# A fused LayerNorm, attention and feed-forward kernel: the head goes tile by tile, a key projection and the folds change place

**Trace summary.** One profiled execution on the slowest core, in us unless ns is written; L12 is line 12 of the kernel. 1 busy time (PEld: TensorE's weight loads), 2 busy tenths in 40 slices (PEclk: granted clock), 3 DMA queues, 4 the chain that ended last, 5 costly groups with the idle time before them and its releaser, 6 DMA issues.

```text
span 728.2 us, 21958 instructions; the slowest of 8 cores (725.1 to 728.2 us)
## 1 busy us (share of the span) xinstructions
PE 681.6 (94%) x9112; PEld 432.3 (59%) x9112; DVE 264.4 (36%) x590; ACT 599.4 (82%) x600; POOL 125.3 (17%) x169
## 2 busy tenths in 40 slices
PE   1699999999999999999999999999999989999996
PEld 0465676667666765676667656665676555444443
DVE  4724322332223322322332233224322343556663
ACT  2566999999999999999999989999999899444443
POOL 5871000000000002000000000012010121366654
PEclk9999999999999999999999999999999999999999
DMA  8959700111010004610110000032024000334332
GB/s 229 283 72 166 135 9 3 16 16 16 4 16 2 2 3 69 107 17 2 17 22 12 16 2 3 2 88 88 2 41 80 1 3 2 109 124 155 134 116 116
DMA packets 13344, 41.87 MB, mean 57 GB/s; under 512 B 1600, under 2 KB 1728, under 8 KB 13248
## 3 DMA queue, kind: packets, MB, share of 16 engines
q0 software_dynamic: 5904, 15.21, 13.7%
q1 hardware_dynamic: 7056, 25.17, 10.4%
q10 hardware_dynamic: 288, 0.10, 0.1%
HBM read 46.76 MB, written 8.39 MB: 76 GB/s over the span
## 4 chain that ended last, share of the span: by engine, by line
PE 86%; DVE 4%; issue 3%; DMA 3%; ACT 3%; POOL 0%; DVEq 0%; SPq 0%; ACTq 0%; POOLq 0%
PE sc L370 18%; PE pv L398 16%; PE fl L217 14%; PE fl L256 8%; PE sc L521 5%; PE fl L343 4%; PE fl L326 4%; PE sc L464 4%; PE fl L464 3%; ACT P L382 2%; DMA aoT<-x 2%; PE fl L422 2%; PE sc L217 1%; DMA wv<-wqkv 1%; PE pv L521 1%
## 5 line engine op out<-in xcount | busy, mean ns | idle before, releaser
L382 ACT ACTIVATE P<-sc,cb 128x1024 bf16<-128x1024 f32 x512 | 528.3, 1114 | 36.4 <-PE sc L370 24.4
L398 PEld LDWEIGHTS pv<-v,P 128*128 128x128 bf16 x4096 | 157.7, 97 | 44.1 <-issue 17.2
L398 PE MATMUL pv<-v,P 128*128 128x65 bf16 x4096 | 173.5, 193 | 5.4 <-DVE ao L414 2.6
L370 PE MATMUL sc<-qT,kT 64*128 64x256 bf16 x2048 | 157.5, 272 | 1.8 <-ACT P L382 1.8
L370 PEld LDWEIGHTS sc<-qT,kT 64*128 64x128 bf16 x2048 | 78.5, 94 | 42.8 <-issue 25.2
L532 ACT ACTIVATE S<-S 128x512 f32<-128x512 f32 x32 | 20.1, 629 | 58.2 <-DVE S L528 58.2
L256 PE MATMUL fl<-wv,S 128*128 128x128 bf16 x960 | 63.6, 219 | 1.8 <-DVE aoT L429 0.4
L256 PEld LDWEIGHTS fl<-wv,S 128*128 128x128 bf16 x960 | 54.1, 98 | 12.4 <-issue 12.2
L217 PE MATMUL fl<-S,wq 128*128 128x512 bf16 x224 | 57.8, 380 | 0.5
L217 PE MATMUL fl<-S,wk 128*128 128x512 bf16 x208 | 53.5, 380 | 3.1 <-DVE ao L414 1.3
L268 DVE CAST v<-fl 128x512 bf16<-128x512 f32 x29 | 20.0, 691 | 78.8 <-PE fl L256 78.8
(11 more groups left out here) (128 smaller groups left out, 555.8 us busy)
## 6 DMA issues: line engine op xcount, KB each, us to landing
xs<-x SPq DMA_DIRECT2D x22, 512.0 KB, 6.0
out<-S SPq DMA_DIRECT2D x15, 512.0 KB, 2.9
aoT<-x SPq DMA_DIRECT2D x8, 512.0 KB, 12.7
wk<-wqkv POOLq DMA_DIRECT2D x8, 256.0 KB, 9.0
wq<-wqkv POOLq DMA_DIRECT2D x8, 256.0 KB, 4.9
wv<-wqkv POOLq DMA_DIRECT2D x8, 256.0 KB, 5.9
bufA<-w1t POOLq DMA_DIRECT2D x4, 512.0 KB, 14.3
bufB<-w POOLq DMA_DIRECT2D x4, 512.0 KB, 25.0
```

The costliest lines, as they stand in the source:

```text
L370: ins = TE.matmul(sc[s][:, 512 * h + QC * i:512 * h + QC * (i + 1)], kT[p % 2][64 * h:64 * (h + 1), 128 * m:128 * (m + 1)], qT[p % 2][64 * ...
L382: exp_in[t] = s_se.inc(SE.activation(P[t % NPB][:], sc[s][:], AF.Exp, bias=cb[p % 2][:], scale=0.125))
L398: ins = TE.matmul(bank[PV0][:, col:col + 65], P[t % NPB][:, off:off + 128], v[p % 2][:, VW * (2 * m + h):VW * (2 * m + h) + 65], start=(u ...
```

**Timings so far.**

| | before |
|---|---|
| median of 3 runs | 728.6 us (728.41 to 823.76) |
| profiled execution, its own time | 729.96 us |
| span of the slowest core in it | 728.2 us |
| TensorE busy (matmul) | 681.6 us, 94% |
| ScalarE busy | 599.4 us, 82% |
| VectorE busy | 264.4 us, 36% |
| GpSimd busy | 125.3 us, 17% |
| chain that ended last | TensorE 86%, VectorE 4%, issue 3%, DMA 3%, ScalarE 3% |

**Computes.**

```python
h  = layernorm(x)                        # x: 8 x 2048 x 1024, f32; mean and variance over 1024
q, k, v = h @ Wq, h @ Wk, h @ Wv         # 16 heads of 64
attn = softmax(q @ k.T * 0.125)          # per head, 2048 x 2048
x = x + (h + (attn @ v) @ Wp)            # seq_preln: residual around (h + attention)
h2 = layernorm(x)
x = x + tanh(((h2 @ W1) @ W2) @ W3 + bias)
```

**Patch.** The LayerNorm of the head goes by single tiles in place of pairs: `ln1_tile` does statistics, power and normalisation of one tile. The mean is negated on VectorE into `ngm`, and the normalisation is `(x + ngm) * rs` in place of `x * rs + nm`; only each fourth tile, which ScalarE normalises, still has its `nm` taken on GpSimd, and all others get it later in one operation on VectorE. The last tile is normalised on VectorE. The head's loop goes by groups with a new order of projections and transposes; the first key weights are asked for when the first tile has landed, and those of the second pair after tile 7 instead of after tile 11. Three groups of the second pair's keys are projected in the head in place of two (before: after the loop; now: two inside the loop, one behind it). Squares of pair 0 move into the loop, and half of the first values' last group moves ahead of the first guard. The other work of the first pair has one key unit less and one folding unit more; the sixth pair has one folding unit less; the unit that stood first in the fourth pair is now the last of the third.

```diff
-        mhalf = sb("mhalf", 2, F32)
+        mhalf = sb("mhalf", 1, F32)
...
+        ngm = sb("ngm", NT, F32)
...
-        w_in = {(1, 0): load_slice(1, 0)}
+        w_in = {}
...
 
         xn1 = [xn[i] if i < NXN else P[i - NXN] for i in range(2 * NXN)]
 
-        def ln1_stats(t):
+        def ln1_tile(t):
+
             need(VE, x_in[t])
             st = st6[t % 4]
             for h in range(2):
                 m = s_ve.inc(VE.bn_stats(st[:, 6 * h:6 * (h + 1)], x_tile[t][:, 512 * h:512 * (h + 1)]))
             need(VE, m)
-            return s_ve.inc(VE.bn_aggr(mv[:, 2 * t:2 * t + 2], st[:]))
-
-        def ln1_power(t, n, m):
-
-            var = mv[:, 2 * t:2 * (t + n)].rearrange("p (t c) -> p t c", c=2)[:, :, 1]
+            m = s_ve.inc(VE.bn_aggr(mv[:, 2 * t:2 * t + 2], st[:]))
             need(VE, m)
-            m = s_ve.inc(VE.tensor_scalar(ve[:, t:t + n], var, EPS, None, ALU.add))
+            s_ve.inc(VE.tensor_scalar(ngm[:, t:t + 1], mv[:, 2 * t:2 * t + 1], -1.0, None, ALU.mult))
+            m = s_ve.inc(VE.tensor_scalar(ve[:, t:t + 1], mv[:, 2 * t + 1:2 * t + 2], EPS, None, ALU.add))
             need(GP, m, gp_ones)
-            m = s_gp.inc(GP.tensor_tensor(rs[:, t:t + n], ve[:, t:t + n], mhalf[:, 0:n], ALU.pow))
-            need(GP, m)
+            m = s_gp.inc(GP.tensor_tensor(rs[:, t:t + 1], ve[:, t:t + 1], mhalf[:, 0:1], ALU.pow))
+            if t % 4 == 0:
+                need(GP, m)
+                nm_in[t] = s_gp.inc(GP.tensor_tensor(nm[:, t:t + 1], ngm[:, t:t + 1], rs[:, t:t + 1], ALU.mult))
+                return
+            eng, sem = (VE, s_ve) if t == NT - 1 else (GP, s_gp)
+            need(eng, m, t1_mm.get(t - 2 * NXN))
+            xn_in[t] = sem.inc(eng.tensor_scalar(xn1[t % (2 * NXN)][:], x_tile[t], ngm[:, t:t + 1],
+                                                 rs[:, t:t + 1], ALU.add, ALU.mult))
 
         nm_in = {}
-
-        def ln1_gp(t):
-            nm_in[t] = m = s_gp.inc(GP.tensor_scalar(nm[:, t:t + 1], mv[:, 2 * t:2 * t + 1], rs[:, t:t + 1],
-                                                     -1.0, ALU.mult, ALU.mult))
-            if t % 4 != 0:
-                need(GP, m, t1_mm.get(t - 2 * NXN))
-                xn_in[t] = s_gp.inc(GP.tensor_scalar(xn1[t % (2 * NXN)][:], x_tile[t], rs[:, t:t + 1],
-                                                     nm[:, t:t + 1], ALU.mult, ALU.add))
 
         def ln1_se(t):
             need(SE, nm_in[t], t1_mm.get(t - 2 * NXN))
             xn_in[t] = s_se.inc(SE.activation(xn1[t % (2 * NXN)][:], x_tile[t], AF.Identity,
                                               bias=nm[:, t:t + 1], scale=rs[:, t:t + 1]))
-
-        def ln1_pair(j):
-
-            if j == 0:
-                ln1_power(0, 1, ln1_stats(0))
-                ln1_gp(0)
-                ln1_power(1, 1, ln1_stats(1))
-                ln1_gp(1)
-                return
-            ln1_stats(2 * j)
-            ln1_power(2 * j, 2, ln1_stats(2 * j + 1))
-            ln1_gp(2 * j)
-            ln1_gp(2 * j + 1)
 
         def ln1_turn(t, eng, sem):
             b = next_bank()
...
             bank_free[b] = sem.inc(SE.copy(dst, src) if eng is SE else VE.tensor_copy(dst, src))
             S_in[t // 4].append(bank_free[b])
 
-        def first_proj(n, g):
-
-            b = next_bank()
-            run(v_mms(0, g, b) if n == 2 else proj_mms(n, 0, g, b))
+        def first_proj(n, p, g):
+
+            b = next_bank()
+            run(v_mms(p, g, b) if n == 2 else proj_mms(n, p, g, b))
             return b
 
-        for j in range(NT // 2 + 1):
-            g = j // 2 - 1
-            if j < NT // 2:
-                ln1_pair(j)
-            if j == 0:
+
+
+        need(GP, x_in[0])
+        w_in[(1, 0)] = load_slice(1, 0)
+        for t in range(4):
+            ln1_tile(t)
+            if t == 0:
+                ln1_se(0)
+            if t == 1:
                 w_in[(0, 0)] = load_slice(0, 0)
-            if j == 1:
-                w_in[(2, 0)] = load_slice(2, 0)
-            if j == 5:
+            ln1_turn(t, SE, s_se)
+        w_in[(2, 0)] = load_slice(2, 0)
+        for g in range(NT // 4 - 1):
+            t0 = 4 * g + 4
+            ln1_tile(t0)
+            ln1_tile(t0 + 1)
+            ln1_se(t0)
+            bk = first_proj(1, 0, g)
+            bq = first_proj(0, 0, g)
+            evict_qk(1, 0, g, bk, SE, s_se)
+            ln1_turn(t0, SE, s_se)
+            evict_qk(0, 0, g, bq, SE, s_se)
+            ln1_turn(t0 + 1, SE, s_se)
+            ln1_tile(t0 + 2)
+            ln1_tile(t0 + 3)
+            if g == 0:
                 w_in[(1, 1)] = load_slice(1, 1)
-            if j % 2 and g >= 0:
-                evict_qk(0, 0, g, held[0], SE, s_se)
-            if j > 0:
-                ln1_turn(2 * j - 2, SE, s_se)
-                last = (VE, s_ve) if 2 * j == NT else (SE, s_se)
-                ln1_turn(2 * j - 1, *last)
-            if j < NT // 2 and j % 2 == 0:
-                ln1_se(2 * j)
-            if g >= 0 and j < NT // 2:
-                if j % 2 == 0:
-                    held = {1: first_proj(1, g), 0: first_proj(0, g)}
-                    evict_qk(1, 0, g, held[1], SE, s_se)
-                else:
-                    held[2] = first_proj(2, g)
-                    evict_v(0, g, held[2], SE, s_se)
-
-
-        run(unit_k(1, 0, squared=False))
-        b = first_proj(1, 3)
+                ln1_turn(6, SE, s_se)
+                ln1_turn(7, SE, s_se)
+                evict_v(0, 0, first_proj(2, 0, 0), SE, s_se)
+            elif g == 1:
+                bv = first_proj(2, 0, 1)
+                ln1_turn(10, SE, s_se)
+                evict_v(0, 1, bv, SE, s_se)
+                ln1_turn(11, SE, s_se)
+                evict_qk(1, 1, 0, first_proj(1, 1, 0), SE, s_se)
+            else:
+                for h in range(3):
+                    square(1, 0, h)
+                    square(0, 0, h)
+                ln1_turn(14, SE, s_se)
+                bv = first_proj(2, 0, 2)
+                ln1_turn(15, VE, s_ve)
+                evict_v(0, 2, bv, SE, s_se)
+                evict_qk(1, 1, 1, first_proj(1, 1, 1), SE, s_se)
+
+
+        b = first_proj(1, 0, 3)
         evict_qk(1, 0, 3, b, VE, s_ve)
-        for g in range(3):
-            square(1, 0, g)
-            square(0, 0, g)
         square(1, 0, 3)
-        b = first_proj(0, 3)
+        b = first_proj(0, 0, 3)
         evict_qk(0, 0, 3, b, SE, s_se)
         square(0, 0, 3)
-        ring["banks"] = [4, 5, 6, 7]
+        evict_qk(1, 1, 2, first_proj(1, 1, 2), SE, s_se)
+        ring["banks"] = [7, 4, 5, 6]
         ring["i"] = 0
-        run(unit_k(1, 1, squared=False))
+        b = next_bank()
+        values = v_mms(0, 3, b)
+        for _ in range(8):
+            next(values)
         guard1(0, next_bank())()
         for t in range(BATCH):
             emit_qk(t)
         guard2(0, next_bank())()
-        b = next_bank()
-        values = v_mms(0, 3, b)
-        for _ in range(16):
+        for _ in range(8):
             next(values)
         guard3(0, next_bank())()
         run(values)
         evict_v(0, 3, b, VE, s_ve)
-        for g in range(2):
+        for g in range(3):
             square(1, 1, g)
         need(GP, x_in[NT - 1])
         for n in (0, 2):
...
-        need(VE, xn_in[NT - 2], xn_in[NT - 1])
+        need(VE, xn_in[NT - 4], xn_in[NT - 2])
+        s_ve.inc(VE.tensor_mul(nm[:], ngm[:], rs[:]))
...
-        N_FOLD = [7, 4, 4, 4, 4, 5, 4]
+        N_FOLD = [8, 4, 4, 4, 4, 4, 4]
...
             mine = [folds.popleft() for _ in range(N_FOLD[p])]
-            if p == 3:
-                units.append(mine.pop(0)())
-            for g in range(2 if p == 0 else 0, 4):
+            for g in range(3 if p == 0 else 0, 4):
                 units.append(unit_k(p + 1, g))
```

**Effect.** Run time stayed within half a per cent, down by 0.49%.

The changed kernel takes 725.26 us (median of 5 runs, 724.59 to 725.81) against 728.89 us for the kernel before on the same chip: ratio 0.9951, 95% interval 0.9936 to 0.9965, so 3.6 us faster. That lies inside the predicted range and 2.7 us above the predicted 722.6 us. A few executions, such as the one of 823.76 us of the kernel before, ran 20 to 100 us longer with a lower clock on half of the cores; all ratios here, and the means over several executions, leave them out.

A forecast was written before the change was run, and what follows sets the result against it. It took the head as bound by a chain of LayerNorm, transpose, copy and projection, and the rest by TensorE. 728.6 - 4.2 (head) - 1.8 (pair 5) = 722.6 us, range 718.5 to 728.0.

The forecast's parts named there:

- the 6.0 us forecast: Whole kernel: 4.2 us from the head plus 1.8 us from the sixteen-group pair 5, taking 728.6 to 722.6 us.
- The head: 4.2 us forecast: Up to the first exponential: column of squares from 58.28 to near 54 us, the first exponential 4.2 us sooner with it.
- the first projection 2.5 us sooner: Head: each tile's power and normalisation following its own statistics start the first projection, at 23.64 us, some 2.5 us sooner.
- two stops of 1.76 us: Head: other TensorE work between a group's last transpose and its keys saves about 3.5 us of these copy waits.
- the extra projection: Head: the third group of pair 1's keys enters, eight matmuls, costing 1.8 us.
- a risk: Head: first key weights asked for only after tile 0 could delay last tiles and first projection by 2 to 3 us.
- The folding: 1.8 us forecast: Pair 5, counted from 0, goes from seventeen to sixteen groups; with TensorE full there, 1.8 us goes.
- TensorE is continuously fed afterwards, so this reaches the end: After the head: TensorE does not stop, so the 4.2 us won at the first exponential shortens the whole kernel.
- The rival: Head: changed weight loads delay last tiles and first projection by 2 to 3 us each; about 730 us, no chance given.

**Why the prediction was right, and which terms were mis-sized.**

**The cause of the 3.6 us.** TensorE reaches the first exponential earlier: at 56.1 us in place of 61.3 us on the mean core (the mean over the eight cores). The eight pairs of heads gave only 0.5 us more, since TensorE stood 1.8 us longer for its own instructions (2.42 us of stops in place of 0.58 on the mean core). With the loads of W3 and Wp cut to almost nothing in both kernels, the distance between them was 5.6 us, near the 6.0 us forecast, and it was made up as forecast: 4.2 us in the head and 2.0 in the pairs, where 4.2 and 1.8 were expected.

**The head: 4.2 us forecast, 4.2 to 5.2 measured, from other parts.** The 5.2 us come from the profiles of the two kernels, the 4.2 us from those with the loads of W3 and Wp cut in both, which leaves the head as it is. The forecast had the first projection 2.5 us sooner; it was 4.0 (23.0 to 19.0 us), and 3.7 in the other two profiles. It had 3.5 us saved from two stops of 1.76 us behind copies of transposed tiles; on the slowest core these two still took 1.8 us, so 1.7 were saved (the 4.8 us that it names for all such stops include one of 1.25 us in front of the first projection itself). And it charged 1.8 us for the extra projection, which was paid. One term was too small and another too large by about as much, so that the total came out near the forecast is in part luck. What the sum missed is the rule behind it: from the first projection on, TensorE works almost without a stop. From there to the column of squares it took 35.0 us before and 34.2 after, one projection more included, and 33.3 us when 128 waits at the front of TensorE's queue delayed the first projection by 8.5 us. So the start of the first projection sets the end of the head, and the last tile does not: its statistics begin at 37.9 us before and at 38.1 us in the changed kernel, whose head ends 5 us sooner. Asking for the first key weights after the first tile has landed was put down in the forecast as a risk; it is 1.3 to 2.4 us of the gain. With that undone alone the changed kernel took 727.7 us in place of 725.3, and with that done alone the kernel before went from 729.1 to 727.8 us; the mean core moved by 1.6 us both times. How the rest divides between the pacing by single tiles and the new order of the projections no run shows.

**The folding: 1.8 us forecast, 1.0 to 2.0 measured, but not from a unit's price.** The forecast took TensorE as full and a unit of folding as 1.8 us wherever it stands. In the sixth pair the seventeenth unit cost 2.5 us (71.8 us with it, 69.3 without); in the first pair the sixteenth cost about half a microsecond (68.5 us with fifteen, 68.9 to 69.3 with sixteen, on cores without a longer stop there). With the old folding put back alone, and the loads of W3 and Wp cut in both, the mean core went from 719.4 to 720.4 us over four executions each, and in the pair that was profiled it differed by 1.8 us. Sixteen units nearly fit between the exponentials, and the seventeenth makes ScalarE wait 2.0 and 0.7 us.

**The step that failed: "TensorE is continuously fed afterwards, so this reaches the end".** It was not. TensorE's instructions come in blocks of 256, and after the change the fetches of these blocks fell into the loads of W3 and Wp: on one core the packets of the four blocks that matter started 2.5 to 2.8 us before the block's first instruction ran, in place of 3.4 to 8.4 us before, and TensorE stood up to 2.13 us in the middle of a run of matmuls. With these loads cut in the changed kernel the stops fell from 2.42 to 0.26 us on the mean core, 1.6 us of that in the pairs in which W3 and Wp load, and the time to 722.3 us; the mean core won 1.8 us by that cut, and 0.8 us by the same cut in the kernel before. With the block edges moved by 128 waits in front of TensorE's instructions, and the loads left in place, the stops fell to 0.34 us. These stops come to the cores unevenly (none on the fastest, 718.1 us; 3.69 us on the slowest, 723.7 us), and the time is that of the slowest: over all executions (33 and 5) the mean core gained 4.8 us, the slowest 3.8, the medians 3.6, where with these loads cut in both kernels (10 and 4 executions) the mean core gained 5.8.

**The rival** that the earlier weights of the second pair and the later first key weights would hold up the last tiles and the first projection did not come about: the last tile's statistics moved by 0.2 us, and the first projection came sooner. That it is the exact place of the block edges, and not the time at which the loads start, that decides whether a stop opens stays open: each run that moved the one moved the other.

**What to carry to other kernels.**

In a head that feeds a busy engine, find the first instruction from which that engine no longer stops, and bring its inputs forward, even at the cost of later loads: two microseconds there came out at the end as 1.3 to 2.4. Price a unit of filling work by its place; what fits between two steps cost about half a microsecond here, what runs in one piece before the pacing engine's next input cost 2.5 us. And when a change moves work against large loads on a long unrolled kernel, look for stops put down to "issue" at equal distances of instructions, and compare the mean of the cores beside the slowest, over several executions: one profiled execution alone put the gain at 5.6 us where it was 4.8.

**What the runs showed of the hardware that was not expected.**

- Bulk loads delay instruction fetches: with 128 to 151 GB/s moved on the core TensorE stood up to 2.1 us at some block edges, at instruction 187 or 188 of 256 by the trace's count, and with W3 and Wp cut the stops in their pairs (1.6 us on the mean core) were gone.
- A wait that is already met takes 0.108 us of TensorE's queue; 128 of them took 13.7 us.
